# A two-layer graph network on one core: four of eight chunk scalings move from VectorE to ScalarE in the second phase, and VectorE's small steps are interleaved

## The edit

In phase B, ScalarE multiplies chunks 4 to 7 of the accumulator rows by 1/deg in place, for the next round, ahead of the wait for the scales of the current one. VectorE keeps the fused multiply-add for chunks 0 to 3 and adds y to chunks 4 to 7 in one instruction of 512 columns. The copy of the names is split in two and takes its place between the halves of the statistics; the reciprocal and the centring of the layer norm are moved between the dependent small steps of `compare_carry`; seven instead of five steps of a round count on `s_chain`.

```diff
--- before.py
+++ after.py
@@ -261,9 +261,10 @@
 
         common = ("row_loaded mv_ready sd_ready act_normed nm_ready compared targets transposed "
                   "relu product summed sum_copied v_ready v_copied added stored")
-        A = phase("a", common + " normed x_loaded h_ready")
+        A = phase("a", common.replace(" act_normed", "") + " normed x_loaded h_ready")
         H = phase("h", "squared_then_ready used")
         H["ready_c"] = pair("h_ready_c_then_b_names_spread")
+        A["act_normed"] = pair("a_act_normed_then_b_rows_scaled")
         s_pre = pair("pre_rows_loaded")
         B = phase("b", common.replace(" stored", "") + " rows_loaded y_loaded a_loaded z_copied z_stored")
         x1_stored = [sem(f"b_x1_stored_{k}") for k in range(RING)]
@@ -500,6 +501,11 @@
 
             sem, n = counted(H["squared_then_ready"], par, i, tail)
             return sem, n * 2 + inc
+
+        def rows_scaled(par, i):
+
+
+            return A["act_normed"][par], i + (IT + (1 - par) + 1)
 
         def spread(par, i, inc=1):
 
@@ -1030,8 +1036,19 @@
                     for d, t in spilled(z_dram[2 * (i - KEPT) + par], hT[:, par, :, :], tail):
                         act.dma_start(d, t).then_inc(B["z_stored"][par], 16)
 
+            def scale_rows(i, par, tail, *_):
+
+                act.wait_ge(*((B["a_loaded"][0], 16 * (IT + 2)) if tail else this(B["a_loaded"], par, i, 16)))
+                for c, q in chunk_parts(tail)[ROWS:]:
+                    t = aux[0:q, par, c, :]
+                    deg = rdeg[0:q, bass.ds((2 * i + par) * CHUNKS + c, 1)]
+                    ins = nc.scalar.activation(t, t, ACT.Copy, scale=deg)
+                ins.then_inc(A["act_normed"][par], 1)
+
             def body_b(before, now, after, ahead):
                 i, par, tail, spill, slot = now
+                if after:
+                    scale_rows(*after[:3])
                 act.wait_ge(*this(B["nm_ready"], par, i))
                 act.wait_ge(*last(B["transposed"], par, i))
                 normalise(B, x1_ring[slot], normed_b, i, par, tail, CHUNKS)
@@ -1050,6 +1067,8 @@
             for par in range(2):
                 copy_sums(B, 0, par, False)
                 copy_v_b(0, par, False, par)
+            act.wait_ge(*this(B["compared"], 0, 0))
+            scale_rows(0, 0, False)
             root(B, (0, 0))
             sweep(act, body_b, (KEPT,), wide=True)
             copy_z(IT, 0, True, 1)
@@ -1169,8 +1188,10 @@
                 chain["n"] += 1
                 ins.then_inc(s_chain, 1)
 
-            def settle():
-                dve.wait_ge(s_chain, chain["at"] + chain["n"])
+            def settle(since=0):
+
+
+                dve.wait_ge(s_chain, chain["at"] + (chain["n"] - since))
 
             def link_(ins):
                 signal(ins)
@@ -1211,7 +1232,8 @@
                 link_(match(A, i, par, tail))
                 mark(par, tail).then_inc(A["compared"][par], 1)
 
-            def compare_carry(i, par, tail):
+            def compare_carry(i, par, tail, scaled):
+
 
                 p = edge_parts(tail)
                 before = 1 - par
@@ -1221,26 +1243,40 @@
                     carried_3[par][:, :, 0:p], psN[par][:, 0:2, 0:p], cols[:, before, 0, ROWS - 1:ROWS],
                     alone[:, before, 1:2].unsqueeze(2).broadcast_to([P, 2, p]), ALU.is_equal, ALU.mult,
                     accum_out=more[:, par, 1:2])
-                link_(nc.vector.scalar_tensor_tensor(
+                signal(nc.vector.scalar_tensor_tensor(
                     carried_2[par][:, 0:p], psN[par][:, 0, 0:p], cols[:, before, 0, ROWS - 2:ROWS - 1],
                     alone[:, before, 0:1].broadcast_to([P, p]), ALU.is_equal, ALU.mult,
                     accum_out=more[:, par, 0:1]))
-                nc.vector.tensor_scalar(alone[0:p, par, :], count[0:p, par, ROWS - 2:ROWS], 1.5, None, ALU.is_lt)
-                link_(nc.vector.scalar_tensor_tensor(
+                invert(B, *scaled)
+                settle(since=1)
+                signal(nc.vector.scalar_tensor_tensor(
                     count[:, before, ROWS - 2:ROWS], more[:, par, :], 2.0, count[:, before, ROWS - 2:ROWS],
                     ALU.mult, ALU.add))
-                link_(mark(before, False))
                 dve.sem_inc(B["compared"][par], 1)
-
-            def scales(ph, i, par):
+                nc.vector.tensor_scalar(alone[0:p, par, :], count[0:p, par, ROWS - 2:ROWS], 1.5, None, ALU.is_lt)
+                settle()
+                signal(mark(before, False))
+                centre(B, *scaled)
+                settle()
+
+            def invert(ph, i, par):
 
                 dve.wait_ge(*this(ph["sd_ready"], par, i))
                 dve.wait_ge(*two_ago(ph["act_normed"], par, i))
+                signal(nc.vector.reciprocal(rs[:, par, :], sd[:, par, :]))
+
+            def centre(ph, i, par):
+
+                nc.vector.scalar_tensor_tensor(nm[:, par, :], mv[:, par, :, 0], -1.0, rs[:, par, :],
+                                               ALU.mult, ALU.mult).then_inc(ph["nm_ready"][par], 1)
+
+            def scales(ph, i, par):
+
                 if ph is A:
                     dve.wait_ge(*two_ago(A["h_ready"], par, i))
-                link_(nc.vector.reciprocal(rs[:, par, :], sd[:, par, :]))
-                nc.vector.scalar_tensor_tensor(nm[:, par, :], mv[:, par, :, 0], -1.0, rs[:, par, :],
-                                               ALU.mult, ALU.mult).then_inc(ph["nm_ready"][par], 1)
+                invert(ph, i, par)
+                settle()
+                centre(ph, i, par)
 
             def chained(body, per):
 
@@ -1337,38 +1373,52 @@
                     x1_slot_free(dve, i, slot)
                 x1_t = x1_ring[slot]
                 y = x1_t if spill else kept(i, par)
-                for c, q in chunk_parts(tail):
+                for c, q in chunk_parts(tail)[:ROWS]:
                     deg = rdeg[0:q, bass.ds(r * CHUNKS + c, 1)]
-                    ins = nc.vector.scalar_tensor_tensor(x1_t[0:q, c, :], aux[0:q, par, c, :], deg, y[0:q, c, :],
-                                                         ALU.mult, ALU.add)
-                ins.then_inc(B["added"][par], 1)
+                    nc.vector.scalar_tensor_tensor(x1_t[0:q, c, :], aux[0:q, par, c, :], deg, y[0:q, c, :],
+                                                   ALU.mult, ALU.add)
+                dve.wait_ge(*rows_scaled(par, i))
+                q = chunk_parts(tail)[ROWS][1]
+                nc.vector.tensor_tensor(x1_t[0:q, ROWS:, :], aux[0:q, par, ROWS:, :], y[0:q, ROWS:, :], ALU.add)\
+                    .then_inc(B["added"][par], 1)
                 dve.wait_ge(*this(B["added"], par, i))
-                for c, q in chunk_parts(tail):
-                    ins = nc.vector.bn_stats(st6[0:q, par, ROWS + c, :], x1_t[0:q, c, :])
-                link_(ins)
+                halves = (chunk_parts(tail)[:ROWS], chunk_parts(tail)[ROWS:])
+                for half in halves:
+                    for c, q in half:
+                        ins = nc.vector.bn_stats(st6[0:q, par, ROWS + c, :], x1_t[0:q, c, :])
+                    signal(ins)
                 if ahead:
                     dve.wait_ge(*this(B["targets"], par, i))
-                    nc.vector.tensor_copy(cols[:, par, 0:2, :], src_tab[:, r + 2, :, :])
-                for c, q in chunk_parts(tail):
-                    ins = nc.vector.bn_aggr(mv[0:q, par, ROWS + c, :], st6[0:q, par, ROWS + c, :])
-                ins.then_inc(B["mv_ready"][par], 1)
+                for k, half in enumerate(halves):
+                    settle(since=1 - k)
+                    if ahead:
+                        ins = nc.vector.tensor_copy(cols[:, par, k, :], src_tab[:, r + 2, k, :])
+                    for c, q in half:
+                        agg = nc.vector.bn_aggr(mv[0:q, par, ROWS + c, :], st6[0:q, par, ROWS + c, :])
                 if ahead:
-                    dve.wait_ge(*this(B["mv_ready"], par, i))
-                    compare_carry(*ahead[:3])
+                    signal(ins)
+                agg.then_inc(B["mv_ready"][par], 1)
+                if ahead:
+                    settle()
+                    compare_carry(*ahead[:3], (i, par))
                     aim(B, *after)
                 elif after:
                     signal(mark(0, True))
-                    dve.sem_inc(s_chain, 2)
-                    chain["n"] += 2
+                    invert(B, i, par)
+                    dve.sem_inc(s_chain, 3)
+                    chain["n"] += 3
                     settle()
+                    centre(B, i, par)
                     aim(B, *after)
                 else:
-                    dve.sem_inc(s_chain, 3)
-                    chain["n"] += 3
-                scales(B, i, par)
-
-            sweep(dve, chained(body_b, 5), (KEPT,), wide=True)
-            done[0] += (RF + 1) * 5
+                    invert(B, i, par)
+                    dve.sem_inc(s_chain, 4)
```

(6 more changed lines are left out.)

## The computation

```python
h = jnp.maximum(_layernorm(x, axis=-1), 0.0)
# layer 0: mean of h over the incoming edges, W_l, and W_r on the node itself
summed = segment_sum(h[src], dst); deg = segment_sum(ones, dst)
x = x + (summed / jnp.maximum(deg, 1.0)[:, None]) @ W_l.T + h @ W_r.T
h = jnp.maximum(_layernorm(x, axis=-1), 0.0)
# layer 1: edge attributes are summed onto their SOURCE node
agg = segment_sum(edge_attr, src)
t = _bn(silu(concatenate([h, agg], axis=1) @ W1 + b1), g1, be1)
t = _bn(silu(t @ W2 + b2), g2, be2)
x = x + t @ W3 + b3
```

## Baseline

| | before |
|---|---|
| time, median of 3 (lowest to highest) | 1495.05 us (1494.09 to 1496.29) |
| profiled execution, its own time / its span | 1495.53 us / 1493.6 us |
| busy: VectorE / TensorE / ScalarE / GpSimd | 1122.0 / 1053.4 / 861.8 / 820.4 us |
| granted TensorE clock, mean | 0.927 |
| busy in 740 to 800 us (phase B): VectorE / TensorE / ScalarE / GpSimd | 53.05 / 50.17 / 42.74 / 41.18 of 60 us |
| share of DMA engines in the same stretch | 0.77 |

### Profiler output for the unedited kernel

How to read it: one execution, slowest core, us unless ns; L and a number is a source line. 1 busy time by engine, 2 the same in 40 slices (tenths; PEclk the granted TensorE clock), 3 DMA queues, 4 the chain that set the end, 5 groups by cost and what they waited for, 6 DMA issues and landing times.

```text
span 1493.6 us, 23752 instructions
## 1 busy us (share of the span) xinstructions
PE 1053.4 (71%) x5484; PEld 755.8 (51%) x5484; DVE 1122.0 (75%) x4741; ACT 861.8 (58%) x1688; POOL 820.4 (55%) x601
## 2 busy tenths in 40 slices
PE   0027677776766666657888888887768887996866
PEld 0016555555555454534555555555545664446755
DVE  1119888888886666649988888987874876778978
ACT  1017777677765555526666666766665544665433
POOL 6757878888888888866766666766561000000000
PEclk9989999999998889888999999999997998999989
DMA  9967888867765666667777777799998996207999
GB/s 278 378 255 178 212 214 210 212 152 177 157 152 134 147 147 148 145 136 168 174 170 170 177 172 180 189 254 260 258 250 282 354 312 216 96 28 276 408 402 365
DMA packets 218723, 321.00 MB, mean 215 GB/s; under 512 B 35504, under 2 KB 86870, under 8 KB 218656
## 3 DMA queue, kind: packets, MB, share of 16 engines
q1 hardware_dynamic: 150872, 272.47, 54.3%
q0 software_dynamic: 62720, 38.57, 20.7%
q10 hardware_dynamic: 5064, 9.29, 1.9%
HBM read 166.46 MB, written 153.80 MB: 214 GB/s over the span
## 4 chain that ended last, share of the span: by engine, by line
POOL 28%; DMA 18%; DVE 17%; issue 16%; PE 13%; SPq 4%; ACT 3%; another core or an unknown queue 1%; DVEq 1%; POOLq 0%; ACTq 0%
POOL acc L858 20%; POOL xin L836 6%; PE ps L1606 6%; DMA acc<-tabs,target_b 4%; DMA acc<-zT,target_b 4%; DVE zT L1197 4%; DMA zT<-x_dram 3%; DMA xin<-acc 2%; POOL acc L878 2%; DVE zT L1347 2%; ACT zT L934 2%; SPq L572 2%; PE ps L1616 1%; PE ps L1582 1%; DVE res L1342 1%
## 5 line engine op out<-in xcount | busy, mean ns | idle before, releaser
L1482 PE MATMUL ps<-zT 128*128 128x512 f32 (+5 forms) x784 | 267.2, 489 | 175.1 <-issue 115.9
L858 POOL DMA_INDIRECT acc<-zT,tabs x196 | 316.1, 1613 | 83.9 <-issue 62.9
L1482 PEld LDWEIGHTS ps<-zT 128*128 128x128 f32 (+1 forms) x784 | 157.6, 210 | 310.3 <-issue 219.9
L878 POOL DMA_INDIRECT acc<-zT,target_b x100 | 155.7, 1557 | 78.1 <-issue 31.9
L878 POOL DMA_INDIRECT acc<-tabs,target_b x96 | 149.6, 1558 | 78.0 <-issue 28.2
L1268 DVE BATCH_NORM_STATS2 zT<-zT 128x6 f32<-128x128 f32 (+1 forms) x384 | 79.6, 279 | 145.7 <-DMA zT<-in_x_dram 136.1
L836 POOL DMA_INDIRECT xin<-in_x_dram,tabs x140 | 143.6, 1026 | 47.4 <-issue 41.8
L1474 PE MATMUL ps<-ident,zT 128*128 128x128 f32 (+1 forms) x784 | 109.7, 285 | 59.3 <-ACT zT L934 54.4
L1616 PE MATMUL ps<-w,hT 128*128 128x128 f32 (+1 forms) x784 | 101.6, 285 | 38.2 <-DVE zT L1438 28.8
L1474 PEld LDWEIGHTS ps<-ident,zT 128*128 128x128 f32 (+1 forms) x784 | 90.2, 147 | 73.2 <-ACT zT L934 65.3
L1379 DVE BATCH_NORM_STATS2 bst<-zT (+1 forms) x168 | 107.6, 683 | 24.1 <-ACT zT L1082 24.1
(11 more groups left out here) (175 smaller groups left out, 2199.5 us busy)
## 6 DMA issues: line engine op xcount, KB each, us to landing
acc<-bst SPq DMA_DIRECT2D x12, 2112.0 KB
acc<-bst SPq DMA_DIRECT2D x48, 528.0 KB
zT<-in_x_dram SPq DMA_DIRECT2D x48, 512.0 KB
zT<-acc SPq DMA_DIRECT2D x48, 512.0 KB
zT<-x_dram SPq DMA_DIRECT2D x42, 512.0 KB, 8.7
out_dram<-zT SPq DMA_DIRECT2D x42, 512.0 KB, 8.1
zT<-row_dram SPq DMA_DIRECT2D x49, 256.0 KB
zT<-in_edge_attr_dram SPq DMA_DIRECT2D x48, 256.0 KB
```

The lines of the kernel that those rows point to most:

```text
L858: pool.indirect_dma_start(acc1, bass.IndirectOffsetOnAxis(ap=target_a[:, k, j:j + 1], axis=0), v[:, j, :], None, compute_op=ALU.add).then_ ...
L878: pool.indirect_dma_start(acc2, bass.IndirectOffsetOnAxis(ap=target_b[:, k, j:j + 1], axis=0), vrow_b[k % RING][:, j, :], None, compute_op ...
L1482: ins = nc.tensor.matmul(psA[:, 0:j + 1, 0:p], t[0:p, j, :], same[0:p, par, at:at + j + 1, 0:p], start=(j == ROWS - 1), stop=(j == 0))
```

## Forecast, written ahead of the run

It took VectorE to bound the first 32 rounds before and ScalarE after: 0.15 to 0.25 us a round gives 5 to 8 us, spilled rounds nothing to 2 us, together 7 us, so 1488 us, range 1477 to 1498.

## Timing with the edit

New time over old: 0.985, so faster.

| | before | after |
|---|---|---|
| time, median (lowest to highest) | 1495.67 us (1494.09 to 1497.28) | 1474.45 us (1468.32 to 1476.02) |
| ratio of the times, 95% interval | | 0.985 (0.982 to 0.9881) |
| profiled execution, its own time / its span | 1495.53 / 1493.6 us | 1476.02 / 1474.1 us |
| busy VectorE / ScalarE | 1122.0 / 861.8 us | 1085.6 / 913.7 us |

What follows compares the result with a forecast made beforehand.

Steps and rivals of the forecast that it cites:

- VectorE set the pace before: First 32 rounds of phase B: VectorE runs with hardly a gap, 9.05 us a round; ScalarE waits 1.76 us for its scales.
- What leaves VectorE: Phase B: four fused steps (1.1 us) leave VectorE, one addition of at most 0.68 us comes; saves at least 0.4 us.
- one wait of 0.26 us before the target step: VectorE's small steps: interleaving should hide waits like this one, 5.4 us over 21, less one more small copy.
- VectorE's round at 8.3 us: First 32 rounds of phase B: VectorE's round after the change, estimated at about 8.3 us.
- ScalarE becomes the limit: First 32 rounds of phase B: after the change ScalarE limits the round, so the gain is 0.25 us, not 0.75.
- ScalarE's loop of 8.8 us: ScalarE in phase B: 7.18 us plus four scalings at 0.40 us each, 1.6 us, closes in about 8.8 us.
- that case: Larger gain if TensorE's late rounds are rare: all of VectorE's 0.75 us over 32 rounds, 1471 us; no chance given.
- One round in five late for TensorE, at 1.1 us each: ScalarE's loop where TensorE is late: about 9.9 us, one round in five, taking back most of a tenth.
- the 0.25 us a round: First 32 rounds of phase B: gain with ScalarE as limit, before late rounds leave 0.15 to 0.25 us.
- The 17 spilled rounds (y comes back from DRAM) and what follows: Spilled rounds: VectorE already waits 11.2 us for y in one buffer, shorter work mostly becomes waiting; gain nothing to 2 us.

## Afterwards

### Why the prediction was wrong

The prediction was 1488 us, a gain of 7 us. The changed kernel took 1474.45 us against 1495.67 us, ratio 0.985 (0.982 to 0.988). The direction was right, the size three times too small, and the time is outside the range of 1477 to 1498 us.

**The main cause of the measured gain is the interleaving of VectorE's small steps, not the work moved to ScalarE.** With the interleaving alone the kernel took 1464.5 us (ratio 0.978, 0.974 to 0.982); with the move alone it took 1489.7 us (0.996, 0.994 to 0.998). In the 32 rounds of phase B that keep y in SBUF (the kept rounds) a round took 9.01 us before, 8.16 us with the interleaving alone, 8.81 us with the move alone and 8.24 us with both.

**VectorE set the pace before: right.** The two parts of the change shorten VectorE's chain, and each alone made the kernel faster. From 690 to 950 us of the profile before VectorE waited 13.7 us for its own earlier steps; no bracket names TensorE, and those that name nothing come to 6.9 us. With the move alone the chain closes over two other engines: ScalarE's normalisation, TensorE's product of the names and VectorE's comparison and small steps take 4.76 + 3.94 = 8.70 us.

**What leaves VectorE: the smaller part was counted and the larger one missed.** Eight fused steps are 2.19 us; four and one addition of 512 columns took 1.14 and 0.68 us, from first start to the statistics 1.77 us instead of 2.22. The saving is 0.45 us, as forecast (at least 0.4). For the interleaving the prediction named one wait of 0.26 us before the target step, and put VectorE's round at 8.3 us. The traces show more. The copy of the names waited 0.16 us for the statistics and the comparison 0.20 us for their aggregation, and with the waits gone the stretch between went from 2.72 to 2.25 us. Behind the last matching step the count, the mark, the target, the reciprocal and the centring stood one after the other, 1.81 us to the next x1, and interleaved they took 1.23 us. Averaged over the kept rounds the two stretches went from 2.66 to 2.35 us and from 1.83 to 1.30 us, 0.84 us together; the round with the interleaving alone is 0.85 us shorter. That kernel's usual round is 8.01 us, and with the 0.45 us of the move VectorE's own round in the whole change is about 7.6 us, an estimate. With only the reciprocal and the centring put between the small steps behind the comparison the kernel gained 17.0 us (1479.1 against 1496.1 us); the other half of the interleaving then gives about 15 us more, the step to 1464.5 us. The Trainium skill's page "VectorE: DVE Perf Modes", section "The DRAIN you can't avoid", says of eight chained VectorE copies that a semaphore behind each, and not only behind the last, costs nothing extra; by its total of 13.88 us these copies are far longer than the small steps here. This trace differs: between steps of 0.15 to 0.35 us three waits a round for the step before showed as 0.16 to 0.26 us of idle time, and the interleaving that took them out was worth 2.2% of the kernel. The measurement decides.

**ScalarE becomes the limit: right.** In the profile after, its normalisation follows its scalings without a gap, and VectorE waits 0.4 us ahead of its comparison. With three chunks scaled on ScalarE instead of four the kernel took 1465.1 us. With each scaling made 0.09 us dearer by a bias column of zeros, the usual round grew by all of the 0.37 us that the four then took longer. So the four chunks on top of the interleaving cost time: the whole change takes 10 us more than the interleaving alone.

**ScalarE's loop of 8.8 us: this is the step that failed.** The four scalings were priced at the normalisation's pace, 0.40 us a chunk, 1.6 us in all. Measured are 0.29 us a chunk, 1.17 us in all. The normalisation is an Identity with a bias column beside its scale column, the scaling is a Copy with the scale column alone; one such instruction lasts 0.48 us against 0.39 us. Another 0.1 us was counted twice, as the first scaling starts 0.49 us after the copy before it starts, not 0.60 us. The loop is 8.22 us. With it the prediction's own VectorE round of 8.3 us would have set the pace, and the time that it gave for that case, 1471 us, is 3 us from the measured one. With the scalings written in the normalisation's form they took 1.54 us, the round 8.59 us and the kernel 1490.2 us (0.996, 0.994 to 0.998): the kernel that the prediction had in mind, at nearly the time that it gave. The Trainium skill's page "ScalarE: Activation LUTs", section "What ACT_TABLE_LOAD costs", gives 186 ns + 0.833 ns a column for immediate operands and about 93 ns more for each column operand. The trace agrees: 0.09 us between the two forms. As the function changes with the column here (Copy or Identity), no run separates the two.

**One round in five late for TensorE, at 1.1 us each: did not come, and was summed wrongly.** A fifth of 1.1 us is 0.22 us a round, and the prediction took off less than 0.1 us; with its own figures next to nothing of the 0.25 us a round would have been left. In the kept rounds after, no wait of ScalarE for the edge products was above 0.92 us. In the profile before seven of the 32 had one of 1.86 to 2.44 us, and each of the seven falls behind a stretch in which TensorE's clock was in part at half (1.2 GHz): in the 6 us ahead of the wait's end the granted clock was 0.72 to 0.80 of full speed (2.4 GHz). Here is the stretch of before that ends with a wait of 2.35 us, and then 700 to 930 us of before and of after: length, busy time of TensorE, its weight loads, VectorE, ScalarE and GpSimd, then granted clock, DMA share and GB/s.

```profile
760.70:766.70 6.00, 4.84 (x24) 4.40 (x25) 5.60 (x31) 3.68 (x7) 4.67 (x3) 0.72 0.61 104
```

```profile
700.00:930.00 230.00, 193.75 (x896) 127.01 (x895) 205.02 (x1091) 159.11 (x330) 158.06 (x102) 0.96 0.76 173
```

```profile
700.00:930.00 230.00, 197.95 (x978) 131.34 (x977) 205.99 (x1147) 205.37 (x476) 177.52 (x112) 1.00 0.84 192
```

TensorE was busy for 84% of it before and 86% after. In that stretch the clock was 1.00 in the four kernels whose kept rounds take 8.5 us or less (the change, the whole and the half of the interleaving without the move, three chunks), and none of them has a late round. It was 0.96 to 0.98 in the three with longer rounds (before, the move alone, the dearer scalings), which have seven, four and four late rounds, every one with a clock of 0.72 to 0.80 ahead of it. Where ScalarE had no slack, with the dearer scalings, a late round took 9.62 to 9.78 us instead of 8.59 us, the 1.1 us that the prediction named. So the late rounds are those in which the clock fell. Why it fell in these three kernels alone stays open: that shorter rounds keep it up fits all seven profiles, but nothing here set the clock by itself.

**The 17 spilled rounds (y comes back from DRAM) and what follows: nothing gained, as forecast, but what happens there is open.** VectorE's waits for y there went from 20.8 us before to 29.3 us after, so shorter work did become waiting. From the first spilled round to the end it is 535.2 us before and 541.9 us after, 537.1 us with the interleaving alone, 537.8 us with its half, 536.3 us with the move alone, 537.7 us with three chunks and 542.8 us with the dearer scalings. These are single executions, and the profiled one lay up to 4 us above its kernel's median, so the small differences say little. After, ScalarE waits 8.0 us in five places there for accumulator rows ahead of its scalings, and these stand ahead of the current round's normalisation, so such a wait holds up a round that has its data. Whether that makes the 6.7 us was not tried. The kernel with the move alone scales four chunks as well and takes 536.3 us, so it can't be the whole reason.

### What to carry to other kernels

Look at the whole run of small dependent instructions on the engine that sets the pace, not at the widest idle bracket: the time from its first to its last start, set against the steps' own pitch where no wait stands between, bounds what interleaving two independent chains can give; what it gives is read at the start of the next round, as a step can end up behind the chain. Price a moved instruction by a row of the same form, as a Copy with one column operand was 0.09 us shorter here than an Identity with two (0.39 against 0.48 us), and that decided whether the gain was 7 or 21 us. And when a change has two parts, ask what each is worth alone: here the part that moved no work at all carried the gain, and moving four chunks on top of it turned the engine with slack into the limit and cost 10 us of it.

### What was not expected of the hardware

- A scaling on ScalarE, 128x128 fp32 in SBUF, starts every 0.29 us as a Copy with a scale column and every 0.385 us as an Identity with a bias column too.
- Small VectorE steps (128x2 to 128x12) that don't wait for each other start 0.08 to 0.14 us apart though each lasts 0.13 to 0.23 us; with a wait for the step before, the next starts 0.19 to 0.42 us later.
- An addition of 512 fp32 columns with both sources in SBUF took 0.68 us, the same as the one of before that reads PSUM.
- Each of the 15 kept rounds, over all seven profiles, in which ScalarE waited 1.86 to 2.44 us for TensorE's edge products had a granted clock of 0.72 to 0.80 in the 6 us ahead; the usual wait is 0.90 us.
